# The side bank's copies on ScalarE: one step behind their products in place of two

## The chip, the cores and the metric

One core of a Trainium2 chip runs the kernel. The metric is the device time of one execution in microseconds; the figure before is the median of three runs. A profile is one more execution, taken with the hardware profiler.

## The reference

Sixteen images of 128 channels x 32 x 32 pass three blocks with residuals, all in float32:

```
x = x + scale(x) * gn(x)                 # group norm, then a per-channel gate from DCT sums (sigmoid)
t = tokens(x)                            # 1024 tokens x 128 channels an image
q, k, v, z = split(ln(t) @ W_qkv)        # 8 heads of 16
o1 = softmax(q k^T / 4) v                # per head, 1024 x 1024 scores
o2 = decay(|i - j|) z                    # fixed exponential decay, rows normalised
t = t + concat(o1, o2) @ W_out + b_out
t = t + moe(ln(t))                       # 8 experts, top 2, relu MLP 128 -> 256 -> 128
```

## The kernel before

The first and longest part handles the images one after the other in a loop over `it`, each iteration in 64 steps `s`. Every engine has its own program, written out in full, with the same loop and the same step numbers; semaphores alone tie them together. The second part, the experts, gathers tokens into blocks by expert and is not touched.

**What a step holds.** In step `s` of image `it`, TensorE issues the two scores of step `s + 1` (`scores`, L876), each with one half of a row of full scores of the next image for the maxima (`full_scores`, L855). In odd steps it then multiplies the exponentials with the values (`values`, L890); at a few even steps listed in `AT_VALUES` half of such a product is put off to there. Last comes a side product, if the step has one. ScalarE takes in step `s` the exponentials of its two scores (`weights`, L1167) and then what else is listed for the step. Each of the two scores has one PSUM bank, so score `i` of step `s + 1` waits for exponential `i` of step `s`. VectorE reduces the full scores to maxima (`maximum`, L1417) and does most of the small work.

**The side bank.** One PSUM bank is shared by all side products of an iteration, about thirty of them. `side_order` numbers them; a product waits until all those before it are read (`side_free`), and its reader waits for `side_ready`. At which step TensorE issues each is fixed:

- step 0, 2: two halves of the image after next are transposed to tokens (`turn_x`, L821), copied by `x_out` (L1117); VectorE takes statistics of these tokens (`moments_of`, L1407) and GpSimd normalises them in place
- step 6, 8: the attention output of the image before is transposed back (`back_o`, L905), copied by `back_o_out` (L1149)
- step 14, 16: the normalised tokens are transposed back (`back_n`, L828), copied by `norm_out` (L1121)
- step 18, 20 and 22, 24: q and k are projected, two halves each (`project`, L833); `projected` makes two copies of each half, one rounded (L1129) and, once that is written, one full (L1132)
- step 42, 44: the second residual is transposed (`turn_t2`, L917), copied by `t2_out` (L1155)
- step 54, 56, 58, 60: values and z (`values_and_z`, L841 and L845), copied by `vz_out` (L1139 and L1145)
- step 4, 48, 50, 52 (`turn_o`), 26, 57 (`turn_maxima`, L864), 32, 36 (`project_out`), 53 (logits) and 62 (`dispatch`): VectorE reads these in the same step

In iteration 0 the first four pairs stand later (`AT_PREP_LATE`); iteration -1 has no exponentials. At steps 0, 16, 32 and 48 ScalarE also copies the finished attention output of eight value products (`copy_o`, L1174), and at step 49 it applies the affine of a coming image (L1110).

**The lag.** ScalarE's copy of a product issued at step `s` stands in its program at step `s + LAG`, behind the exponentials of that step; `LAG` is 2, and the second half of k is copied after `LAG - 1`. VectorE's statistics of the four quarters stand at `LAG + 1 + quarter % 2` behind the product and wait for the copy.

**Who follows the copies.** GpSimd subtracts the rounded from the full q and k (`split`, L671), which waits for the second half's copies. Between the two splits and ahead of the first it sends tokens to their experts with eight scattered writes a batch (`send`, L708): first batch, split of q, second batch, split of k. SyncE then loads rows of q and k into stacked layouts; the first group of q is queued behind the load of the maxima of step 26 and waits for the scores up to step 32. VectorE's `shift` (L1425, L1426) turns maxima into the row that the scores subtract.

Of the kernel before, what the change touches and what calls it, by code (L numbers as in the profile page):

```python
# [91 lines left out]
AT_TURN_T2 = (42, 44)  # L92
# [4 lines left out]
AT_DISPATCH = 62  # L97

AT_VALUES = (10, 12, 28, 30, 38, 40, 46)
LAG = 2  # L100

LEAD = 40

# [102 lines left out]
def build(nc, a, out):  # L206
# [3 lines left out]
    with ExitStack() as ctx:  # L210
# [863 lines left out]
        def _(act):  # L1074
# [22 lines left out]
            def excite_late(n):  # L1097
                lo, hi = ROUNDS[1]
                rows, at = ((SPLITS, 10), (P, 11))[n - 5]
                act.wait_ge(side_ready, side_at["excite", 0, n] + 1)  # L1100
                act.activation(se[0:rows, at, lo:hi], ps[0:rows, SIDE_BANK, 0:hi - lo], ACT.Exp,
                               scale=-1.0).then_inc(setup_act, 1)
                act.wait_ge(setup_act, 2 + n - 4)
                act.sem_inc(side_free, 1)
# [3 lines left out]
            def affine(k):  # L1108
                act.wait_ge(x_in[k % X_BUFS], x_loads(k))
                act.activation(x_buf[k % X_BUFS], x_buf[k % X_BUFS], ACT.Identity, scale=slope[:, k:k + 1],  # L1110
                               bias=offset[:, k:k + 1]).then_inc(x1_done, 1)
# [49 lines left out]
            def weights(k, s):  # L1161
                u, p = divmod(s, 2)
                if p == 0 and k * UNITS + u >= 2:
                    act.wait_ge(value_done, k * UNITS + u - 1)
                for i in range(2):
                    act.wait_ge(score_ready, 2 * (k * STEPS + s) + i + 1)
                    act.activation(probs[:, u % 2, step_head(k, s, i), :], ps[:, E_BANK + i, :], ACT.Exp,  # L1167
                                   scale=DH ** -0.5).then_inc(exp_done, 1)

            def copy_o(k, n):  # L1170
                act.wait_ge(value_done, k * UNITS + (n + 1) * TILES)
                if k:
                    act.wait_ge(side_ready, side_at["turn_o", k - 1, n] + 1)
                act.activation(o_sb[n], ps[:, O_BANK, :], ACT.Copy).then_inc(o_copied, 1)  # L1174
# [16 lines left out]
            for it in range(-1, IMAGES + 1):  # L1191
                here, nxt, prep, post = 0 <= it < IMAGES, it + 1 < IMAGES, it + 2 < IMAGES, it >= 1
                at_turn, at_back, at_q, at_k = AT_PREP_LATE if it == 0 else AT_PREP
                at_vz, at_max0 = (AT_VZ, AT_MAX0) if it >= 0 else (AT_VZ_FIRST, AT_MAX0_FIRST)
                for s in range(STEPS):
                    if here:
                        weights(it, s)
                    if s == 0 and post:
                        copy_o(it - 1, 3)
                    if here and s in (16, 32, 48):  # L1200
                        copy_o(it, s // 16 - 1)
                    if it == IMAGES - 1 and s in AT_HIGH_W:
                        n = AT_HIGH_W.index(s)
                        act.wait_ge(w_raw_in, 32)
                        at, raw = ((W1H, w_in_raw), (W2H, w_out_raw))[n]
                        act.activation(w_parts[:, :, at:at + FF], raw.rearrange("p (e c) -> p e c", c=FF),
                                       ACT.Copy).then_inc(w_high, 1)
                    if it == 0 and s - LAG in AT_EXCITE[5:7]:
                        excite_late(AT_EXCITE.index(s - LAG))
                    if it == 0 and s == AT_AFFINE_LATE:  # L1210
                        act.wait_ge(setup_done, 3)
                        affine(2)
                    if s == AT_AFFINE and 0 <= it < IMAGES - 3:
                        affine(it + 3)
                    if prep and s - LAG in at_turn:
                        x_out(it + 2, at_turn.index(s - LAG))
                    if post and s - LAG in AT_BACK_O:
                        back_o_out(it - 1, AT_BACK_O.index(s - LAG))
                    if prep and s - LAG in at_back:
                        norm_out(it + 2, at_back.index(s - LAG))  # L1220
                    if prep and s - LAG in at_q:
                        projected("q", it + 2, at_q.index(s - LAG), q_f, q_parts)
                    for c, late in enumerate((LAG, LAG - 1)):
                        if prep and s == at_k[c] + late:
                            projected("k", it + 2, c, k_f, k_parts)
                    if post and s - LAG in AT_TURN_T2:
                        t2_out(it - 1, AT_TURN_T2.index(s - LAG))
                    if post and s == AT_GAP:
                        exp_gap(it - 1)
                    if nxt and s - LAG in at_vz:  # L1230
                        vz_out(it + 1, at_vz.index(s - LAG))
# [39 lines left out]
        def _(dve):  # L1271
# [280 lines left out]
            for it in range(-1, IMAGES + 1):  # L1552
                here, nxt, prep, post = 0 <= it < IMAGES, it + 1 < IMAGES, it + 2 < IMAGES, it >= 1
                at_turn, at_back, at_q, at_k = AT_PREP_LATE if it == 0 else AT_PREP
                at_vz, at_max0 = (AT_VZ, AT_MAX0) if it >= 0 else (AT_VZ_FIRST, AT_MAX0_FIRST)
                for s in range(STEPS):
                    for unit in max_units(it, s):
                        maximum(unit // STEPS, unit % STEPS)
                    if it < 0 and s == AT_MOMENTS:
                        aggregate(1)  # L1560
                    for n in (0, 1, 2, 3, 4, 7):
                        if it == 0 and s == AT_EXCITE[n]:
                            excite_late(n)
                    if it == 0 and s == AT_ROOT:
                        projection(1)
                    if it == 0 and s == AT_GATED:
                        sigmoid_small(1)
                    if it == 0 and s == AT_EXCITE[7] - 1:
                        sigmoid_wide(1)
                    if here and s == (AT_MAX1 if it else AT_MAX1_FIRST):  # L1570
                        shift(it, 1)
                    for quarter in range(4):
                        if prep and s == at_turn[quarter // 2] + LAG + 1 + quarter % 2:
                            if quarter == 0:
                                dve.wait_ge(n1_done, it + 2)
                            moments_of(x_tok, 0, quarter, side_at["turn_x", it + 2, quarter // 2], bn1_done)
                    if post and s == AT_TURN_O3:
                        scale_o(it - 1, 3)
                    if here and s in AT_FORWARD:
                        fade_forward(it, AT_FORWARD.index(s))  # L1580
                    if here and s in AT_BACKWARD:
                        fade_backward(it, AT_BACKWARD.index(s))
                    for c in range(HALVES):
                        if post and s == AT_OUT[c]:
                            add_attention(it - 1, c)
                    if nxt and s == at_max0:
                        shift(it + 1, 0)
                    if it == IMAGES - 1 and s == AT_BIAS:
                        bias_out()
                    for quarter in range(4):  # L1590
                        if post and s == AT_TURN_T2[quarter // 2] + LAG + 1 + quarter % 2:
                            if quarter == 0 and it >= 2:
                                dve.wait_ge(n2_done, it - 1)
                            moments_of(n2_row, 1, quarter, side_at["turn_t2", it - 1, quarter // 2], bn2_done)
                    if post and s == AT_LOGITS:
                        logits_out(it - 1)
                    if post and s in AT_PICK:
                        choose(it - 1, AT_PICK.index(s))
                    if here and s in AT_TURN_O:
                        scale_o(it, AT_TURN_O.index(s))  # L1600
                    if post and s == AT_DISPATCH:
                        places(it - 1)
                    if post and s == AT_GATES:
                        gates(it - 1)
# [107 lines left out]
```

## Time and profile before

| | us |
|---|---|
| median of 3 runs | 2412.41 |
| lowest, highest run | 2411.95, 2437.68 |
| span of the profiled execution | 2663.0 |
| TensorE, VectorE, ScalarE, GpSimd busy in it | 2213.5, 1836.0, 1494.7, 1021.2 |
| first score of image 1 to first score of image 2 | 107.05 |
| the same for image 6 | 118.92 |

The span runs from the first to the last instruction of the profiled execution; the profile has no other time for it. Times of rows count from the span's start. TensorE's matmuls are pipelined, so those next to one another overlap in their rows, and so do ScalarE's operations by some 0.1 us. A row with "x2" merges two instructions in a row and gives the time of both. PE is TensorE's matmuls, DVE VectorE, ACT ScalarE, POOL GpSimd; "q" behind an engine is its instruction sequencer.

### The profile page before, as it was taken

The page shows a single profiled execution, that of the slowest core. Times are in us where ns is not written, and L with a number is a line of the kernel's source. Part 1 is how long each engine was busy: PE and PEld are TensorE (multiplying, and loading weights), DVE is VectorE, ACT ScalarE, POOL GpSimd, SP SyncE. Part 2 cuts the span into 40 slices and gives each one's busy share as a digit, 9 for nine tenths or more (in the row PEclk, how much of TensorE's full clock was granted, in tenths as well). Part 3 has the DMA queues.
Part 4 walks back from the last instruction along what each step waited for, and adds up shares of the span by engine and source line. Part 5 has one row for each costly group of instructions (what it writes and reads, how often), then busy time and mean ns, then how long its engine had stood idle before and what let it go on. Part 6 is the DMA issues. An engine that isn't in the chain of part 4 may idle for free.

```text
span 2663.0 us, 35930 instructions
## 1 busy us (share of the span) xinstructions
PE 2213.5 (83%) x12448; PEld 985.6 (37%) x12448; DVE 1836.0 (69%) x2613; ACT 1494.7 (56%) x2897; POOL 1021.2 (38%) x1479
## 2 busy tenths in 40 slices
PE   2789998999989999998989999998897277676744
PEld 1333333333324333333434333333332255555633
DVE  5767887877878787888878778787731455555532
ACT  1147877767667676767767676766653033333320
POOL 2202224434241433424143432431404465655564
PEclk9969999989989898999999888898965588878765
DMA  5311223121222212122221212220102366555549
GB/s 167 55 25 25 36 55 89 34 49 40 45 51 51 58 29 54 36 47 48 56 59 29 53 36 47 43 55 26 49 1 93 121 231 191 168 161 168 167 139 345
DMA packets 100989, 215.11 MB, mean 81 GB/s; under 512 B 30224, under 2 KB 50392, under 8 KB 100376
## 3 DMA queue, kind: packets, MB, share of 16 engines
q1 hardware_dynamic: 78000, 166.96, 25.2%
q0 software_dynamic: 17280, 35.95, 3.9%
q10 hardware_dynamic: 5528, 9.91, 1.1%
q8 instruction: 99, 1.62, 0.3%
q14 instruction: 82, 0.67, 0.1%
HBM read 104.30 MB, written 61.23 MB: 62 GB/s over the span
## 4 chain that ended last, share of the span: by engine, by line
PE 63%; ACT 11%; another core or an unknown queue 7%; issue 7%; DMA 4%; POOL 4%; DVE 2%; SPq 1%; ACTq 1%; POOLq 0%; DVEq 0%
PE ps L876 27%; PE ps L890 19%; ACT region L1167 6%; PE ps L833 3%; DMA region<-y_dram 2%; PE ps L841 1%; PE ps L855 1%; PE ps L845 1%; PE ps L910 1%; PE ps L1019 1%; PE ps L1021 1%; POOL y_dram L763 1%; PE ps L923 1%; PE ps L899 1%
## 5 line engine op out<-in xcount | busy, mean ns | idle before, releaser
L1417 DVE TENSOR_REDUCE row_max<-ps 128x1 f32<-128x1024 f32 x1024 | 1235.4, 1216 | 347.2 <-PE ps L855 224.1
L1167 ACT ACTIVATE region<-ps 128x512 f32<-128x512 f32 x2048 | 1116.8, 596 | 566.1 <-PE ps L876 491.1
L876 PE MATMUL ps<-big 50*128 50x512 f32 x2048 | 889.8, 503 | 105.7 <-ACT region L1167 74.6
L855 PE MATMUL ps<-big 48*128 48x512 f32 x2048 | 887.7, 502 | 20.4 <-DMA big<-k_parts 14.8
L876 PEld LDWEIGHTS ps<-big 50*128 50x128 f32 x2048 | 361.2, 200 | 826.4 <-ACT region L1167 650.2
L890 PE MATMUL ps<-region 128*32 128x512 f32 (+1 forms) x4992 | 637.3, 586 | 0.7 <-ACT region L1167 0.7
L855 PEld LDWEIGHTS ps<-big 48*128 48x128 f32 x2048 | 362.7, 202 | 44.5 <-DVE row_max L1417 25.6
L763 POOL DMA_INDIRECT y_dram<-region x284 | 272.6, 960 | 201.5 <-ACT region L1251 123.0
L708 POOL DMA_INDIRECT xs_dram<-region,slot x256 | 249.7, 975 | 80.8 <-issue 71.7
L1019 PE MATMUL ps<-big 128*128 128x512 f32 x284 | 139.4, 491 | 110.9 <-DMA big<-w_dram 39.4
L693 POOL TENSOR_TENSOR region<-region 128x256 f32<-128x256 f32 x64 | 44.8, 732 | 446.1 <-DVE region L1463 446.1
L890 PEld LDWEIGHTS ps<-region 128*32 128x32 f32 x4992 | 102.4, 113 | 201.8 <-issue 200.4
L1243 ACT ACTIVATE region<-ps,big 128x512 f32<-128x512 f32 x71 | 49.0, 690 | 213.7 <-remote 132.1
L644 POOL TENSOR_TENSOR norm_v<-norm 128x8 f32<-128x8 f32 x32 | 6.8, 212 | 406.1 <-DVE norm L1407 406.1
L658 POOL TENSOR_TENSOR region<-region,norm_v 128x256 f32<-128x256 f32 x256 | 155.3, 638 | 6.6 <-POOL norm_v L652 2.9
L1634 DVE TENSOR_TENSOR big<-ps,big 128x512 fp32r<-128x512 f32 x71 | 48.9, 689 | 146.5 <-ACT big L1237 78.3
L1644 DVE TENSOR_SCALAR big<-ps,big 128x512 fp32r<-128x512 f32 x142 | 105.6, 744 | 62.8 <-remote 28.6
L1021 PE MATMUL ps<-big 128*128 128x512 f32 x284 | 127.9, 450 | 0.0
L1020 PE MATMUL ps<-big 128*128 128x512 f32 x284 | 127.8, 450 | 0.0
L1019 PEld LDWEIGHTS ps<-big 128*128 128x128 f32 x284 | 61.4, 216 | 148.4 <-ACT region L1243 60.5
L1647 DVE SCALAR_TENSOR_TENSOR big<-ps,big 128x512 fp32r<-128x512 f32 x142 | 106.6, 751 | 5.0
L1251 ACT ACTIVATE region<-ps,region 128x128 f32<-128x128 f32 x284 | 81.1, 374 | 27.5 <-remote 22.5
(182 smaller groups left out, 2019.2 us busy)
## 6 DMA issues: line engine op xcount, KB each, us to landing
big<-w_dram SPq DMA_DIRECT2D x71, 514.0 KB
big<-q_parts SPq DMA_DIRECT2D x384, 64.0 KB, 2.4
big<-k_parts SPq DMA_DIRECT2D x372, 64.0 KB, 2.4
region<-xs_dram SPq DMA_DIRECT2D x71, 264.0 KB
region<-y_dram SPq DMA_DIRECT2D x16, 1024.0 KB, 9.9
region<-in_x SPq DMA_DIRECT2D x28, 512.0 KB, 5.3
t_dram<-region SPq DMA_DIRECT2D x16, 512.0 KB, 3.4
out<-region ACTq DMA_DIRECT2D x16, 512.0 KB, 5.9
```

The costliest lines, as they stand in the source:

```text
L658: last = pool.tensor_tensor(some, some, v[:, row, t:t + 2].unsqueeze(2).broadcast_to([P, 2, P]), op)
L708: pool.indirect_dma_start(xs_dram[:, :], bass.IndirectOffsetOnAxis(ap=slot[:, n * TILES + t:n * TILES + t + 1], axis=0), n2_row[:, t, :], ...
L763: pool.indirect_dma_start(y_dram[:, :], bass.IndirectOffsetOnAxis(ap=xs[b % XS_BUFS][:, j, INDEX_COL:INDEX_COL + 1].bitcast(I32), axis=0), ...
L855: mm = pe.matmul(ps[:, M_BANK + 2 * (n % 2) + c, :], lane_rows(q_stack[k % 2], h, SHIFT_ROW)[:, t * P:(t + 1) * P], lane_rows(k_stack[k % ...
L876: pe.matmul(ps[:, E_BANK + i, :], lane_rows(k_stack[k % 2], h, STACK)[:, t * P:(t + 1) * P], lane_rows(q_stack[k % 2], h, STACK)[:, c * BA ...
L890: mm = pe.matmul(ps[32 * r:32 * r + 32, O_BANK, cols], v_aug[k % 2][:, t, g * GROUP + r, :], probs[:, u % 2, r, cols], start=(t == 0), sto ...
L1019: pe.matmul(dst, w[:, high_at:high_at + P], high, start=start, stop=False)
L1020: pe.matmul(dst, w[:, high_at:high_at + P], low, start=False, stop=False)
L1021: return pe.matmul(dst, w[:, low_at:low_at + P], high, start=False, stop=stop)
L1167: act.activation(probs[:, u % 2, step_head(k, s, i), :], ps[:, E_BANK + i, :], ACT.Exp, scale=DH ** -0.5).then_inc(exp_done, 1)
L1417: dve.tensor_reduce(row_max[:, h * TILES + t:h * TILES + t + 1], ps[:, at:at + 2, :], AX.XY, ALU.max).then_inc(max_done, 1)
L1647: dve.scalar_tensor_tensor(h_low[b % 2][f], src, w[:, NEG_B1 + f:NEG_B1 + f + 1], h_high[b % 2][f].bitcast(F32), ALU.max, ALU.subtract).th ...
```

## The change

Copies by ScalarE stand one step behind their product, at step `s + 1`, behind the exponentials of that step. The second half of k is copied one step behind, as before. VectorE's statistics get a constant of their own, 3, and so keep their steps. The exponentials of the late gate in iteration 0, which use `LAG` too, also come one step sooner.

```diff
-LAG = 2
+LAG, MOMENT_LAG = 1, 3
...
-                    for c, late in enumerate((LAG, LAG - 1)):
+                    for c, late in enumerate((LAG, LAG)):
                         if prep and s == at_k[c] + late:
                             projected("k", it + 2, c, k_f, k_parts)
...
-                        if prep and s == at_turn[quarter // 2] + LAG + 1 + quarter % 2:
+                        if prep and s == at_turn[quarter // 2] + MOMENT_LAG + quarter % 2:
...
-                        if post and s == AT_TURN_T2[quarter // 2] + LAG + 1 + quarter % 2:
+                        if post and s == AT_TURN_T2[quarter // 2] + MOMENT_LAG + quarter % 2:
```

## Rows read from the trace of the kernel before

**Rows 1.** The page's first line.

```profile
span 2663.0 us, 35930 instructions
```

**Rows 2.** Windows of images 1 and 6: busy us (instructions), granted clock, DMA share, GB/s.

```profile
core 0: us, PE busy (x) PEld busy (x) DVE busy (x) ACT busy (x) POOL busy (x), PEclk, DMA share, GB/s
273.97:381.02 107.05, 103.40 (x677) 39.78 (x678) 93.21 (x126) 82.17 (x155) 25.57 (x48) 0.98 0.22 41
849.21:968.13 118.92, 111.89 (x677) 41.42 (x678) 93.81 (x130) 82.83 (x155) 43.57 (x73) 0.90 0.22 46
```

**Rows 3.** Waits of TensorE: waiter <- releaser: us in total, times, longest.

```profile
PE ps L833 <- ACT region L1132: 15.1, 28, 1.3
...
PE ps L828 <- ACT region L1121: 9.0, 14, 0.8
PE ps L864 <- ACT region L1139: 8.7, 15, 0.6
```

**Rows 4.** Timeline of image 1, steps 7 to 9: start, us, instruction, [idle before].

```profile
285.50 0.39 PE L876 MATMUL ps<-big 50*128 50x512 f32 x1
...
285.83 0.66 PE L905 MATMUL ps<-ident,region 128*128 128x128 f32 x4
...
288.27 0.49 PE L876 MATMUL ps<-big 50*128 50x512 f32 x1
...
285.70 1.09 ACT L1167 ACTIVATE region<-ps 128x512 f32<-128x512 f32 x2 [0.70 <-PE ps L876]
287.00 1.09 ACT L1167 ACTIVATE region<-ps 128x512 f32<-128x512 f32 x2 [0.22 <-PE ps L876]
```

**Rows 5.** Timeline of image 1, steps 16 to 18, TensorE and ScalarE.

```profile
301.28 0.63 PE L828 MATMUL ps<-ident,region 128*128 128x128 f32 x4 [0.63 <-ACT region L1121]
...
302.18 0.49 PE L876 MATMUL ps<-big 50*128 50x512 f32 x1
...
300.55 0.59 ACT L1121 ACTIVATE region<-ps 128x512 f32<-128x512 f32 x1
```

**Rows 6.** Timeline of image 1, steps 22 to 25, TensorE and ScalarE.

```profile
312.07 1.12 PE L833 MATMUL ps<-region,wk 128*128 128x512 f32 x2 [0.46 <-ACT region L1132]
...
315.98 1.12 PE L833 MATMUL ps<-region,wk 128*128 128x512 f32 x2 [0.46 <-ACT region L1132]
...
313.72 1.09 ACT L1167 ACTIVATE region<-ps 128x512 f32<-128x512 f32 x2 [0.72 <-PE ps L876]
314.69 0.61 ACT L1129 ACTIVATE k_parts<-ps 128x512 fp32r<-128x512 f32 x1
315.33 0.60 ACT L1132 ACTIVATE region<-ps 128x512 f32<-128x512 f32 x1
315.82 1.08 ACT L1167 ACTIVATE region<-ps 128x512 f32<-128x512 f32 x2
317.14 0.60 ACT L1129 ACTIVATE k_parts<-ps 128x512 fp32r<-128x512 f32 x1 [0.24 <-PE ps L833]
```

**Rows 7.** Timeline of image 1, steps 57 and 58, TensorE, ScalarE and VectorE.

```profile
372.44 0.38 PE L864 MATMUL ps<-ident,row_max 128*32 128x128 f32 x2 [0.58 <-ACT region L1139]
...
371.69 0.60 ACT L1139 ACTIVATE region<-ps 128x512 f32<-128x512 f32 x1
...
371.00 1.23 DVE L1417 TENSOR_REDUCE row_max<-ps 128x1 f32<-128x1024 f32 x1
```

**Rows 8.** Timeline of image 6, steps 20 to 28, GpSimd and ScalarE.

```profile
884.34 0.96 POOL L708 DMA_INDIRECT xs_dram<-region,slot  x1 [0.30 <-issue]
890.17 2.79 POOL L671 TENSOR_TENSOR q_parts<-region,q_parts 128x256 fp32r<-128x256 f32 x4 [4.87 <-ACT region L1132]
...
893.73 1.06 POOL L708 DMA_INDIRECT xs_dram<-region,slot  x1 [0.28 <-POOL region L703]
...
902.69 0.96 POOL L708 DMA_INDIRECT xs_dram<-region,slot  x1 [0.30 <-issue]
...
885.51 0.60 ACT L1167 ACTIVATE region<-ps 128x512 f32<-128x512 f32 x1 [2.16 <-remote]
...
905.18 1.08 ACT L1167 ACTIVATE region<-ps 128x512 f32<-128x512 f32 x2 [0.75 <-remote]
```

## The prediction

> **What bounds the kernel now.** I read the page's head first, then the busy times of whole images, then who waits for whom, and last the timeline of single steps. The profiled execution spans 2663.0 us [rows 1]; the three unprofiled runs have a median of 2412.41, so the profile is 250.6 us (10.4%) longer than what is timed, and the page gives no other time of its own. A saving in the attention loop is counted in us against 2663.0 and carried in us to 2412.41, since the same steps run in both. The runs reach from 2411.95 to 2437.68, so 1% (24.1 us) is about what a measurement of this kernel can tell from no change.
>
> The windows over two images [rows 2] give the limit. In image 1, 107.05 us long, TensorE is busy for 103.4, VectorE for 93.2, ScalarE for 82.2. TensorE sets the pace, and ScalarE can hurt only where it makes TensorE wait. The waits of TensorE [rows 3] show three that the side bank causes: the projections wait 15.1 us for the second copy of the projection before (28 times), the second transposition of the normalised image 9.0 us for the copy of the first (14 times), and the transposition of the maxima 8.7 us for the copy of the second value product (15 times). Their sum, 32.8 us, is the most that a pure removal of these waits could give.
>
> **Where a single copy stands.** In TensorE's program a side product comes last in its step, and the scores of the next step but one come behind it. So the exponentials of that step cannot start before the product is done, and a copy that waits for the product has a place ready. One case [rows 4]: the product of step 6 runs from 285.83 to 286.49, the exponentials of step 7 start at 285.70 and take 1.09. A copy starts 0.97 behind its pair of exponentials (as 313.72 to 314.69 in [rows 6]), at 286.67, behind the product's end, and so waits for nothing. It pushes the exponentials of step 8 from 287.00 to 287.16 (0.49 from copy to exponential, 315.33 to 315.82 in [rows 6]). The first ends at 287.76 instead of 287.60, and the next score that needs it is issued at 288.27. That leaves 0.5 us of cover; without the cover each copy would cost 0.16. This holds for the copies of x, of the attention output, of the values and of the second residual: cost nothing, gain nothing. At steps 10 and 46 half of the value products are put off, the step is shorter, and the cover may fail. No row of mine shows that order; between 0 and the whole 0.16 each I take 0.07, near the lower end because most of the cover has to go first. Sum: a loss of 0.15 an image. A gain there is excluded, since TensorE waits for no copy in these steps.
>
> **Part 1, steps 15 to 17.** ScalarE's step 16 holds the copy of the finished output and, behind it, that of the first normalised half, which TensorE's second transposition awaits for 0.63 [rows 5]. With the change this copy stands at step 15, and the exponentials of step 17 take its place at 300.55. The second ends 1.09 later at 301.64, and 0.05 later (copy to product, 315.93 to 315.98 in [rows 6]) the second score of step 18 can go: 301.69 in place of 302.18. Gain 0.49; the exponential is the new limit, or it would be 0.63.
>
> **Part 2, the projections, steps 18 to 25.** Each needs two copies. Now the loop from one projection to the next is [rows 6]: 1.65 from its start to the exponentials behind it (312.07 to 313.72), 0.97 to the first copy, 0.64 to the second, 0.60 for that and 0.05 to the next projection, 3.91 in all, as measured (312.07 to 315.98). With the copies right behind the product the loop is another: 1.12 for the product, 0.04 to the first copy (317.10 to 317.14, where the kernel before already copies one step behind), 0.64 to the second copy, 0.49 to the exponentials, 1.08 for the pair, 0.05 to the second score, 0.33 from it to the product (285.50 to 285.83 in [rows 4]): 3.75. TensorE's wait for a copy turns into one of scores for exponentials. Gain 0.16 in each of three loops, 0.48. The last copy, that of the second k half, keeps its step.
>
> **Part 3, steps 56 to 59.** The transposition of the maxima in step 57 waits 0.58 for a copy that ScalarE makes in step 58 [rows 7]. The copy moves to step 57, and the transposition 0.58 up. VectorE's maximum ahead of the shift ends at 372.23, the transposition then at 372.24, so the shift and the z product behind it move by the same. I take 0.55, since the two ends are so close.
>
> VectorE's statistics keep their steps; their semaphore is only met earlier, and nobody waits for them longer. ScalarE's wait for a product has queued behind it only the exponentials, which need a later score. SyncE queues q's stack loads behind those of the maxima and behind step 32 of the scores, so an earlier copy starts no transfer earlier there. GpSimd does react, as told next.
>
> **The sum without stalls**: 0.49 + 0.48 + 0.55 - 0.15 = 1.37 an image. Images 1 to 13 have all parts: 17.8. Iteration 0 has parts 2 and 3 (1.0), iteration 14 part 3 and the loss (0.4). Together 19 us.
>
> **The sum with stalls.** Image 1 takes 107.05, image 6 118.92 at a granted clock of 0.90 in place of 0.98 [rows 2]. In ten of the images (3 to 8, 10 to 13) ScalarE stands for some 2 us or more ahead of the first exponential of step 21, with no event of the kernel to end it, and goes on when GpSimd's eight scattered sends are over: 885.51 against 885.30 [rows 8]. What is gained ahead of that (0.49 and the first loop) is then swallowed, and the loops behind it run at the lower clock, where no copy is what TensorE waits for, leaving 0.55 - 0.15 = 0.4 an image. Against this GpSimd waits 4.87 us for the second q copies [rows 8], which move from behind step 22's exponentials to behind step 21's, about 1.5 us up. Its second eight sends end at 903.65, and the second stall ends at 905.18; if it moves with them, 1.5 us more. So a stalled image gives 0.4 to 1.9, ten of them 4 to 19, and with the three others (4.1) and the ends (1.4) the sum is 9.5 to 24.5. The clean sum of 19 lies inside it, and I take it: 2412.4 - 19 = 2393 us (2644 in the profile's terms), the range of this case 2388 to 2403.
>
> The Trainium skill (Runtime: NRT & Kernel Launch, Instruction fetch mechanics) says that engines take their instructions in blocks of 256 and that crossing into the next is mostly hidden. By that rule the standing time should not be there: the sum would be the clean one, 19, the lower end of 9.5 would fall away and the second rival below with it. The 2.16 us in [rows 8] disagree with "mostly hidden", if a block is what ScalarE stood for, which no row here names. In its program the same instructions come ahead of that exponential before and after the change, in another order.
>
> **Rivals.** (1) The stalls shrink by more than the sends move, since the steps around them are freer and the clock falls less. For it: image 1 shows 11.9 us less than image 6. Against it: the sends are as many. If two us of these 11.9 go in ten images, on top of 19, the time is 2373 (2360 to 2388). (2) The stalls swallow everything but part 3: 14 times 0.4, under 9 us, 2403 to 2412. For it: the resumption within 0.2 us of the last send; against it: GpSimd's second batch does come earlier. (3) Slower: the second batch starts 8.4 us after the first ends (893.73 after 885.30, [rows 8]), with the change about 6.9. If an engine's instructions that arrive now in the last 1.5 us of that gap then arrive only behind the second batch, each stalled image gets one more stall. Its price is half of 11.9, 5.9 us, in ten images 59, less the 9 of the lower sum: 2462. It decides only if the arrival lies in these 1.5 us of 8.4, some 1 in 6, and then not in each image.
>
> **How the numbers follow.** Forecast 0.46, rival 1 0.26, rival 2 0.18, rival 3 0.10. The range from 2368 to 2412 takes in the first two rivals but for the lower tail of rival 1, and leaves out rival 3, about 0.17. Faster by over 1% is under 2388.3: rival 1 and a little of the forecast, 0.30. Slower by over 1% is rival 3, 0.10; the rest, 0.60, is within.
>
> **What the profile after would show.** Right: the transpositions of back_n and of the maxima wait no longer for copies; the projections' waits are gone, and scores wait longer for exponentials; the projections stand 3.75 apart in image 1, which shortens to about 105.7; GpSimd waits some 1.5 us less for q's copies. Wrong: image 1 as long as before, a new wait of ScalarE for products with TensorE idle behind it, or another stall between steps 21 and 30.

## The result and the profile after

The changed kernel has a median of 2408.21 us in 20 runs (2403.08 to 2423.93), the kernel before, run beside it, 2422.36 (2407.69 to 2437.68). The ratio is 0.9955, with a 95% interval from 0.9935 to 0.9974: 0.45% faster, some 11 us, 6 to 16. The forecast was faster by 19 us, 0.8%. So the sign and the range held, and the size did not: more than a third of the gain is missing. The sum of the prediction started from 2412.41, the median of three runs; twenty runs of the same kernel have 2422.36. So 2408.21 is only 4 us under that start, and the gain has to be read from the ratio.

The profiled execution of before behind [rows 1] was itself disturbed, so rows of after are compared below with a second profile of the unchanged kernel (run before_again), which spans 2428.0 us. The page's first line, after:

```profile
span 2404.7 us, 35930 instructions
```

The waits of TensorE, after (waiter <- releaser: us in total, times, longest), to be set against [rows 3]:

```profile
PE ps L876 <- ACT region L1167: 27.5, 67, 1.3
...
PE ps L855 <- DVE row_max L1417: 6.8, 15, 1.1
...
PE ps L833 <- ACT region L1132: 4.1, 4, 1.3
...
PE ps L828 <- ACT region L1121: 0.8, 1, 0.8
```

The same view of the unchanged kernel's second profile:

```profile
PE ps L833 <- ACT region L1132: 23.1, 45, 1.3
PE ps L876 <- ACT region L1167: 22.6, 46, 1.3
...
PE ps L828 <- ACT region L1121: 9.0, 14, 0.8
PE ps L864 <- ACT region L1139: 8.8, 15, 0.6
...
PE ps L855 <- DVE row_max L1417: 5.4, 12, 1.1
```

The three waits for the side bank are gone: 23.1 to 4.1, 9.0 to 0.8, and that of the transposed maxima (L864) is listed no longer. Only part of them comes back as longer waits of scores for exponentials (L876, 22.6 to 27.5) and for row maxima (L855, 5.4 to 6.8). The named waits therefore fall by 30 us, and the time falls by 11. The list cannot say where the rest went, since it counts only time in which the rows show TensorE idle. Windows can, over images 1 to 13, from the first score of image 1 to that of image 14 (us, then busy us and instructions of each engine, granted clock, DMA share, GB/s). Before:

```profile
core 0: us, PE busy (x) PEld busy (x) DVE busy (x) ACT busy (x) POOL busy (x), PEclk, DMA share, GB/s
266.57:1655.77 1389.20, 1338.64 (x8803) 522.37 (x8803) 1221.95 (x1674) 1067.17 (x2002) 551.22 (x924) 0.99 0.25 52
```

And after: images 1 to 13, then image 1, image 2, image 3, and steps 55 to 57 of image 2 and of image 3.

```profile
263.75:1641.46 1377.71, 1353.01 (x8803) 527.75 (x8803) 1213.23 (x1674) 1065.94 (x2002) 551.64 (x924) 0.98 0.25 52
263.75:370.90 107.15, 105.58 (x678) 41.27 (x678) 92.44 (x126) 82.05 (x155) 25.41 (x48) 0.97 0.22 41
370.90:474.99 104.09, 102.64 (x679) 39.99 (x679) 93.15 (x130) 81.93 (x155) 43.92 (x73) 1.00 0.30 73
474.99:582.07 107.08, 105.50 (x677) 41.40 (x678) 93.17 (x130) 82.03 (x155) 43.89 (x73) 0.97 0.25 51
459.66:464.82 5.16, 5.16 (x37) 2.99 (x36) 4.23 (x8) 3.75 (x7) 0.00 (x0) 1.00 0.01 2
563.72:571.91 8.19, 8.19 (x38) 4.48 (x38) 4.46 (x8) 3.85 (x7) 0.00 (x0) 0.58 0.01 2
```

The images shorten by 1389.20 - 1377.71 = 11.5 us, which is the measured change. But TensorE's busy time rises by 14.4 us with the same 8803 matmuls. Some 10 us of that are no work. They stand in steps 20 to 25, the projections; image 2 before, then after:

```profile
403.42:415.14 11.72, 10.34 (x55) 3.15 (x54) 9.33 (x10) 9.45 (x18) 8.25 (x11) 1.00 0.09 30
401.74:413.29 11.55, 11.11 (x56) 3.45 (x56) 8.56 (x10) 9.78 (x18) 9.51 (x13) 1.00 0.11 37
```

The idle time falls from 1.38 to 0.44 us and the steps shorten by 0.17. After, a score that waits for its exponential stands behind another score whose modelled end reaches up to it (rows of part 2 below), so a wait that was listed has become one that is not. The other source is the clock. Image 3 is 2.99 us longer than image 2, and 3.03 of that stand in three steps, 55 to 57, where the granted clock is 0.58 instead of 1.00; in the mean of the thirteen images these steps are 0.35 longer, 4.6 us in all. What the other steps add and take away cancels.

The starts of the first score of each step, averaged over images 1 to 13, say where each microsecond goes. A step here runs from the start of its first score to that of the next step's; TensorE issues that score in the step before of its program, so the logits of its step 53 lie in step 54 of the table. This table is worked out from the traces (us; "wide" is explained with the runs; steps not listed differ by no more than 0.02):

```
steps   before_again after norm_only proj_only vz_only before_wide after_wide after_wide_late
10-14      7.32       7.29    7.32     7.32     7.32      7.32       7.30       7.28
16-19      7.24       6.75    6.75     7.24     7.25      7.25       6.75       6.75
20-25     11.74      11.55   11.74    11.55    11.74     11.74      11.55      11.56
31-32      3.34       3.65    3.39     3.76     3.36      3.38       3.67       3.36
33-45     19.69      19.64   19.79    19.65    19.67     19.68      19.64      19.65
46-48      4.62       4.55    4.62     4.62     4.63      4.63       4.55       4.55
54         3.73       3.73    3.73     3.72     3.73      3.78       3.78       3.78
55-57      6.34       6.69    6.33     5.84     6.34      5.16       5.16       5.16
58-59      4.59       3.86    4.58     4.65     3.86      4.58       3.88       3.87
```

After against before: 0.49 (steps 16 to 19), 0.19 (20 to 25), 0.73 (58 to 59) and 0.15 in the small rows are gained, 0.31 (31 to 32) and 0.35 (55 to 57) are given back. The balance is 0.90 an image, 11.7 in thirteen, against the 11.5 of the windows.

### The profile page after: what moved, and what is told of

It is laid out like the page before. It is cut to its first block, busy times and chain, and to the rows that moved or that the text cites. A ratio compares the mean times of both kernels' runs of the same rounds, so it can differ in the third digit from the quotient of the medians.

```text
span 2404.7 us, 35930 instructions
## 1 busy us (share of the span) xinstructions
PE 2083.0 (87%) x12448; PEld 950.1 (40%) x12448; DVE 1831.8 (76%) x2613; ACT 1481.2 (62%) x2897; POOL 1023.5 (43%) x1479
## 4 chain that ended last, share of the span: by engine, by line
PE 63%; POOL 9%; issue 8%; ACT 7%; DMA 6%; DVE 4%; SPq 1%; ACTq 1%; POOLq 0%; DVEq 0%
PE ps L876 27%; PE ps L890 18%; POOL y_dram L763 6%; ACT region L1167 4%; PE ps L833 3%; DMA big<-w_dram 2%; DVE row_max L1417 2%; DMA y_dram<-region 2%; PE ps L855 2%; PE ps L841 2%; PE ps L845 2%; PE ps L910 1%; DMA region<-y_dram 1%; PE ps L923 1%; PE ps L899 1%
## 5 line engine op out<-in xcount | busy, mean ns | idle before, releaser
L876 PE MATMUL ps<-big 50*128 50x512 f32 x2048 | 856.5, 480 | 44.9 <-ACT region L1167 27.5
L855 PE MATMUL ps<-big 48*128 48x512 f32 x2048 | 851.3, 480 | 22.3 <-DMA big<-k_parts 14.9
L876 PEld LDWEIGHTS ps<-big 50*128 50x128 f32 x2048 | 346.8, 189 | 721.3 <-ACT region L1167 669.1
L890 PE MATMUL ps<-region 128*32 128x512 f32 (+1 forms) x4992 | 592.1, 547 | 0.7 <-ACT region L1167 0.7
L855 PEld LDWEIGHTS ps<-big 48*128 48x128 f32 x2048 | 348.0, 192 | 50.2 <-DVE row_max L1417 29.6
L1019 PE MATMUL ps<-big 128*128 128x512 f32 x284 | 124.3, 438 | 76.8 <-DMA big<-w_dram 75.8
L1020 PE MATMUL ps<-big 128*128 128x512 f32 x284 | 116.7, 411 | 0.0
L1021 PE MATMUL ps<-big 128*128 128x512 f32 x284 | 116.6, 410 | 0.0
L1019 PEld LDWEIGHTS ps<-big 128*128 128x128 f32 x284 | 55.7, 196 | 100.0 <-DMA big<-w_dram 88.5
L681 POOL TENSOR_TENSOR chosen<-pick 128x64 bf16<-128x64 f32 x16 | 5.1, 318 | 201.1 <-DVEq L1509 201.1
```

Source lines behind the costliest of these rows:

```text
L855: mm = pe.matmul(ps[:, M_BANK + 2 * (n % 2) + c, :], lane_rows(q_stack[k % 2], h, SHIFT_ROW)[:, t * P:(t + 1) * P], lane_rows(k_stack[k % ...
L876: pe.matmul(ps[:, E_BANK + i, :], lane_rows(k_stack[k % 2], h, STACK)[:, t * P:(t + 1) * P], lane_rows(q_stack[k % 2], h, STACK)[:, c * BA ...
L890: mm = pe.matmul(ps[32 * r:32 * r + 32, O_BANK, cols], v_aug[k % 2][:, t, g * GROUP + r, :], probs[:, u % 2, r, cols], start=(t == 0), sto ...
L1019: pe.matmul(dst, w[:, high_at:high_at + P], high, start=start, stop=False)
L1020: pe.matmul(dst, w[:, high_at:high_at + P], low, start=False, stop=False)
L1021: return pe.matmul(dst, w[:, low_at:low_at + P], high, start=False, stop=stop)
```

## Experiments

**Theory.** The shorter steps are there and add up. Two things give part of it back: behind the sixteen narrow matmuls of the gate's logits (sixteen rows of the trace, two for each of the eight matmuls that the program writes) the granted clock falls in some images (steps 55 to 57), and GpSimd's split of k, which now starts earlier, lies beside a scan of VectorE behind which the next row maximum stands in VectorE's program (steps 31 to 32). **Rivals:** the step gains are smaller than the trace suggests or do not add; the standing times of [rows 8] swallow them; the falls come from something other than the narrowness of those matmuls.

**before_again**, the unchanged kernel. Diff: none.

> The kernel before, unchanged, for a second profile: the first spans 2663.0 us, the changed kernel's 2404.7, so their traces are not alike in more than the change. Theory (clock): the steps of images 1 to 13 last as in the clean image of the first profile (step 17 1.92, steps 20 to 25 11.73, steps 58 and 59 4.59 us), the standing times at steps 21 and 29 are few, the span is some 2405 to 2435, and behind the gate logits TensorE's granted clock falls in fewer or shorter stretches (steps 55 to 57 about 6.1 us in the mean) than in the changed kernel (6.7). Rival (stalls): standing times at steps 21 and 29 recur in most images, and they are what differs from the changed kernel; then steps 55 to 57 are alike in both. Ratio 1.00.

Measured: 0.9987 [0.9958, 1.0017], median 2422.49 us, span 2428.0. There is no standing time ahead of steps 21 and 29 in images 2 to 13. It belonged to the one execution that [rows 1] shows, and the rival that it swallows the gain, and the part of the forecast built on it, fall. Each trace here is one execution; the ratios are from 6 to 20.

**vz_only, norm_only, proj_only**: one kind of copy alone is made one step behind its product, each other kind stays at two (k's second half at one). Each kind gets a constant of its own, which stands where `LAG` stood; only the constants are shown.

```diff
-LAG = 2
+LAG, MOMENT_LAG = 2, 3
+X_LAG, O_LAG, N_LAG, Q_LAG, K_LAG, T_LAG, V_LAG = 2, 2, 1, 2, (2, 1), 2, 2    # norm_only
+X_LAG, O_LAG, N_LAG, Q_LAG, K_LAG, T_LAG, V_LAG = 2, 2, 2, 1, (1, 1), 2, 2    # proj_only
+X_LAG, O_LAG, N_LAG, Q_LAG, K_LAG, T_LAG, V_LAG = 2, 2, 2, 2, (2, 1), 2, 1    # vz_only
```

> Only the copies of values and z one step behind, all else as before. Theory (by steps): step 58 lasts 1.86 in place of 2.62 and step 59 2.00 in place of 1.97, 0.73 us less in each of 15 images, 11 us; nothing else moves; if the lower clock in steps 55 to 57 costs as before, ratio 0.9955, and if it costs more, up to 0.999. Rival: this part is the whole saving of the change, and the rest (normalised image, projections) gives nothing: ratio 0.9955 and that of the others 1.000.

Measured: 0.9965 [0.9935, 0.9994], median 2416.58; images 1 to 13 take 1380.2 us, 9.0 less than before. Steps 58 to 59 go from 4.59 to 3.86, and no other group moves by more than 0.02: part 3 is worth 0.73 an image.

> Only the copies of the normalised image one step behind, all else as before. Theory (by steps): steps 16 to 19 last 6.75 in place of 7.24 us, 0.49 in each of 13 images, all other groups of steps as in the kernel before (20 to 25 11.74, 31 and 32 3.35, 58 and 59 4.58); 6 us, ratio 0.997, blurred by the lower clock in steps 55 to 57. Rival: TensorE's wait moves to the projections and steps 18 to 25 give it back; then 16 to 25 sum to 18.99 as before.

Measured: 1.0002 [0.9977, 1.0028], median 2422.03; images 1384.7 us, 4.5 less. Steps 16 to 19 lose 0.49 as worked out. The 0.05 and 0.10 more in steps 31 to 45 stand in image 12 alone (5.01 and 21.01 us, beside one more fall of the clock); the other twelve images keep 3.25 and 19.69. The ratio missed the expected 0.997: the 4.5 us are those of the trace, and the timed runs cannot tell them from nothing.

> Only the copies of the projections q and k one step behind, all else as before. Theory (by steps, and GpSimd beside VectorE): steps 20 to 25 last 11.55 in place of 11.74; GpSimd's second batch and its split of k come 1.9 us sooner, the split then runs beside VectorE's scan of step 30, which takes about 1.08 in place of 0.48, and steps 31 and 32 last 3.65 in place of 3.35: a loss of 0.1 an image, ratio 1.000 to 1.002. Rival: the longer steps 31 and 32 come from the rows of the maxima landing later because the images are shorter, not from the split; then 3.35 here.

Measured: 1.0007 [0.9984, 1.0030], median 2421.27; images 1386.3 us, 2.9 less. Steps 20 to 25 lose only 0.19, and steps 31 to 32 get 0.42 longer: in this trace the part by itself costs more than it saves, and the timed runs cannot tell it from nothing. The 2.9 us are there only because steps 55 to 57 stood at 5.84 in this trace. So the give-back in steps 31 to 32 comes with the copies of q and k.

**before_wide, after_wide**: the sixteen logit matmuls of step 53 take the gate's 8 columns eight times over, 64 columns, and VectorE reads one of the eight copies, so the logits are the same.

```diff
-        gate_c = sb("gate_c", [P, EXPERTS])
+        gate_c = sb("gate_c", [P, TILES, EXPERTS])
...
-                    mm = pe.matmul(ps[:, SIDE_BANK, t * EXPERTS:(t + 1) * EXPERTS], t2[:, t * P:(t + 1) * P], gate_c[:, :],
+                    mm = pe.matmul(ps[:, SIDE_BANK, t * TILES * EXPERTS:(t + 1) * TILES * EXPERTS], t2[:, t * P:(t + 1) * P],
+                                   gate_c[:, :, :].rearrange("p r e -> p (r e)"),
...
```

> The kernel before, with the gate logits' right-hand side repeated to 64 columns (eight copies of the same eight, of which VectorE reads one), so that TensorE has more columns to work on in the same sixteen matmuls of step 53. Theory (clock): the matmuls keep their 0.11 us spacing, as those of 128 columns do in the value projections, the granted clock no longer falls in steps 55 to 57, these last 5.2 us in place of about 6.1, some 0.9 in each of 14 images: 13 us faster, ratio 0.994 to 0.996. Rival (stalls): the clock there is not what costs; ratio 0.999 to 1.001.

> The changed kernel with the same widened logits. Theory (clock): what the change saves in the steps (1.5 us an image by the two traces, some 20 in all) is there, and the lower clock in steps 55 to 57 gave half of it back; without that, images 2 to 13 last 104.0 to 104.4 us, steps 55 to 57 5.2, and the time is 20 us under that of the kernel before with the same edit: ratio to the kernel before 0.985 to 0.988. Rival (stalls): what was given back is lost elsewhere, and the difference of the two widened kernels is the same 11 us as between the two kernels: ratio 0.995.

Measured: before_wide 0.9944 [0.9923, 0.9964], median 2414.42, images 1374.9 us; after_wide 0.9859 [0.9821, 0.9898], median 2388.95, images 1359.2 us. before_wide is shorter than the kernel before although it does more work. After, image 3, steps 54 to 57, timeline (start, us, instruction):

```profile
561.83 1.95 PE L923 MATMUL ps<-gate_c,region 128*128 128x8 f32 x16
564.42 2.08 PE L841 MATMUL ps<-wvz,region 128*128 128x128 f32 x8
566.42 0.79 PE L876 MATMUL ps<-big 50*128 50x512 f32 x1
567.58 1.93 PE L890 MATMUL ps<-region 128*32 128x512 f32 x8
```

The same stretch of after_wide:

```profile
563.39 2.00 PE L923 MATMUL ps<-gate_c,region 128*128 128x64 f32 x16
565.99 1.16 PE L841 MATMUL ps<-wvz,region 128*128 128x128 f32 x8
567.07 0.50 PE L876 MATMUL ps<-big 50*128 50x512 f32 x1
567.73 1.07 PE L890 MATMUL ps<-region 128*32 128x512 f32 x8
```

The sixteen matmuls take as long with 64 columns as with 8 (2.00 against 1.95). Behind the narrow ones the same eight value rows take 2.08 instead of 1.16, eight others 1.93 instead of 1.07, nearly twice, as at 1.2 GHz instead of 2.4. The windows of after_wide say the same of images 1 to 13, and of steps 55 to 57 of image 3:

```profile
267.65:1626.82 1359.17, 1333.57 (x8801) 517.68 (x8802) 1213.21 (x1674) 1064.91 (x2002) 551.86 (x924) 1.00 0.25 53
565.32:570.48 5.16, 5.16 (x37) 2.99 (x36) 4.23 (x8) 3.75 (x7) 0.00 (x0) 1.00 0.02 3
```

Granted clock 1.00, 5.16 us in place of 8.19. In the four traces with widened logits (these two, after_wide_late and norm_vz_wide) steps 55 to 57 show no fall in any of images 1 to 13; in the nine without, they are longer than 5.2 us in 1 to 10 of the thirteen. With the falls out of both, the change makes 0.9859/0.9944 = 0.9915, and 15.7 us in images 1 to 13, against 0.9955 and 11.5 with them. The falls are shown as the place of a loss in both kernels. That the change makes them more frequent is not shown. It rests on two traces after (6.69 and 6.56, falls in 10 and 9 images of 13) against one before (6.34, 6 images); norm_only, proj_only and vz_only have 8, 5 and 9, and the disturbed profile of the kernel before has 8. The intervals of the wide and the plain pair overlap.

**norm_vz_wide**: before_wide with the copies of the normalised image and of the values at one step, the projections' left at two.

```diff
+X_LAG, O_LAG, N_LAG, Q_LAG, K_LAG, T_LAG, V_LAG = 2, 2, 1, 2, (2, 1), 2, 1
```

> The kernel before with widened logits, and only the copies of the normalised image and of values and z one step behind; the projections and all others two. Theory (by steps): steps 16 to 19 6.75, 20 to 25 11.74, 31 and 32 3.35, 46 to 48 4.62, 58 and 59 3.86; against the widened changed kernel 0.19 and 0.07 more and 0.3 less an image, so no difference that can be told: ratio to the kernel before 0.985 to 0.987. Rival: the single copies of x, attention output and second residual, put at nothing, or the projections carry much of the saving; then 0.989 or more.

Measured: 0.9875 [0.9846, 0.9905], median 2393.56, images 1361.0 us. The ratio lies between the expectation (0.985 to 0.987) and the rival (0.989 or more), and its interval takes in both. The images are within 2 us of those of after_wide, and steps 31 to 32 stay at 3.38: in the traces, moving q and k earlier brings 0.19 and costs 0.29 there.

**after_wide_late**: after_wide, and GpSimd starts the split of k only once the first score of step 32 has been issued and completed.

```diff
                 if it + 2 < IMAGES:
+                    if it >= 0:
+                        pool.wait_ge(score_ready, 2 * (it * STEPS + STEPS // 2) + 1)
                     split(it + 2, 1)
```

> The changed kernel with widened logits, and GpSimd's split of k held until the first score of step 32 is done. Theory (GpSimd beside VectorE): the scan of step 30 takes 0.48 again, steps 31 and 32 last 3.35 in place of 3.67, 0.3 less in each of 13 images, 4 us under the widened changed kernel: ratio to the kernel before 0.982 to 0.985. Rival: the wait there is for the rows of the maxima, whose landing does not depend on the split; then 3.67 and 0.986.

Measured: 0.9883 [0.9853, 0.9913], median 2392.82, images 1355.3 us, 3.9 less than after_wide; steps 31 to 32 at 3.36. The steps came as expected, the ratio did not: 0.982 to 0.985 lies outside the interval. So the 3.9 us are shown in one trace, image by image, and the timed runs do not confirm them. Steps 30 to 32 of image 6 before (before_again), VectorE's two scans and GpSimd's split of k:

```profile
852.81 0.48 DVE L1463 TENSOR_TENSOR_SCAN region<-fade,tail,region 128x128 f32<-128x128 f32 x1
855.46 1.06 DVE L1463 TENSOR_TENSOR_SCAN region<-fade,region 128x128 f32<-128x128 f32 x1
...
854.09 2.97 POOL L671 TENSOR_TENSOR k_parts<-region,k_parts 128x256 fp32r<-128x256 f32 x4
```

After, with the score that follows:

```profile
843.92 1.10 DVE L1463 TENSOR_TENSOR_SCAN region<-fade,tail,region 128x128 f32<-128x128 f32 x1
847.19 0.47 DVE L1463 TENSOR_TENSOR_SCAN region<-fade,region 128x128 f32<-128x128 f32 x1
...
843.95 2.96 POOL L671 TENSOR_TENSOR k_parts<-region,k_parts 128x256 fp32r<-128x256 f32 x4
...
846.20 0.50 PE L855 MATMUL ps<-big 48*128 48x512 f32 x1 [0.47 <-DVE row_max L1417]
```

And after_wide_late:

```profile
832.93 0.48 DVE L1467 TENSOR_TENSOR_SCAN region<-fade,tail,region 128x128 f32<-128x128 f32 x1
835.58 0.94 DVE L1467 TENSOR_TENSOR_SCAN region<-fade,region 128x128 f32<-128x128 f32 x1
...
834.81 2.23 POOL L671 TENSOR_TENSOR k_parts<-region,k_parts 128x256 fp32r<-128x256 f32 x3 [1.91 <-PE ps L878]
```

Whichever scan lies beside the split takes twice its time. Before, that is the second one, which nobody awaits at once. After, the split starts earlier against the steps and meets the first one, and TensorE's score of step 32 waits 0.47 for the row maximum behind it. Held back, it meets the second again. The groups by line and shape (count | busy us, mean ns) say it for the whole run of before_again:

```profile
L1463 DVE TENSOR_TENSOR_SCAN region<-fade,region 128x128 f32<-128x128 f32 x112 | 60.7, 542 | 0.7 <-DVE bias_tab L1525 0.6
L1463 DVE TENSOR_TENSOR_SCAN region<-fade,tail,region 128x128 f32<-128x128 f32 x16 | 7.7, 484 | 0.6
...
L671 POOL TENSOR_TENSOR q_parts<-region,q_parts 128x256 fp32r<-128x256 f32 x60 | 43.3, 753 | 65.1 <-ACT region L1132 65.1
```

and after:

```profile
L1463 DVE TENSOR_TENSOR_SCAN region<-fade,region 128x128 f32<-128x128 f32 x112 | 54.5, 487 | 0.7 <-DVE bias_tab L1525 0.6
L1463 DVE TENSOR_TENSOR_SCAN region<-fade,tail,region 128x128 f32<-128x128 f32 x16 | 12.4, 776 | 0.6
...
L671 POOL TENSOR_TENSOR q_parts<-region,q_parts 128x256 fp32r<-128x256 f32 x60 | 41.9, 736 | 39.1 <-ACT region L1132 38.8
```

The scans together are even a little shorter (68.4 to 66.9 us), but the sixteen on the path, the first of each image, rise from 484 to 776 ns. The last row is the cause upstream: GpSimd waits 65.1 us for q's copies before and 38.8 after. The Trainium skill (GPSIMD Engine Reference, Specifications) says that GpSimd shares its interfaces to SBUF with VectorE and contends with VectorE instructions that have two SBUF inputs. The scan reads two, and the rows agree: 1.10 beside the split, 0.48 without it.

**before_split, after_split**: the logit matmuls are issued in two halves, eight rows behind each half of the value products of step 53, to see whether spreading the narrow work does what widening it does. `gate_logits` takes the tiles of its half; the part that calls it:

```diff
...
+                    if here and post and s == AT_LOGITS:
+                        values(it, s // 2, 0)
+                        gate_logits(it - 1, range(TILES // 2))
+                        values(it, s // 2, 1)
+                        gate_logits(it - 1, range(TILES // 2, TILES))
+                    elif here and s % 2:
...
```

> The kernel before, with the sixteen narrow logit matmuls of step 53 issued in two halves, half of that step's value products ahead of each; nothing is widened. Theory (clock): what lets the granted clock fall in steps 55 to 57 is the unbroken row of narrow matmuls of 1.9 us; broken in two the fall is rarer, steps 55 to 57 last 5.2 to 5.6 us in the mean in place of 6.3, about 10 us faster, ratio 0.995 to 0.997. Rival: only the columns in sum count, not how they are spread; then 6.3 and 1.000.

> The changed kernel with the same split of the logits. Theory (clock): steps 55 to 57 last 5.2 to 5.6 us in place of 6.7, and the difference from the split kernel before comes to the steps' own 1.5 less the 0.3 at steps 31 and 32, 1.2 us in each of 13 images, some 16 us: ratio to the kernel before 0.987 to 0.990. Rival (only columns count): the falls stay, 6.7, ratio 0.995 to 0.996.

Measured: before_split 0.9999 [0.9962, 1.0037], median 2420.63, images 1382.0 us; after_split 0.9972 [0.9941, 1.0002], median 2414.11, images 1380.5 us. Step 54 becomes 0.3 longer (4.00 and 4.03 for 3.73). Steps 55 to 57 take 5.28 in before_split (a fall in 1 image of 13) and 6.40 in after_split (in 6). Both ratios missed their expectations (0.995 to 0.997, 0.987 to 0.990); the first met its own in the steps of its trace alone, an execution 7 us under the median of its runs. So the narrow matmuls still bring falls in halves, and widening them is the one edit that ended the falls. Whether halves make them rarer stays open, with one trace of each kernel.

**after_again**, the changed kernel a second time. Diff: none.

> The changed kernel once more, for a second trace of its falls of the clock. Theory: steps 55 to 57 last over 6.3 us in the mean of images 1 to 13 again (the kernel before and three parts of the change showed 5.8 to 6.3), the other groups of steps repeat to 0.05 us. Rival (chance): the mean of 6.7 was this one execution, and the second is at or under 6.3. Ratio 0.995 to 0.996 in either case.

Measured: 0.9968 [0.9935, 1.0001], median 2412.96, images 1378.1 us, steps 31 to 32 at 3.75 (3.62 without image 12, where the clock fell once more) and 55 to 57 at 6.56. Both give-backs recur.

## Why the prediction was off in size

**What bounds the kernel** was right. TensorE sets the pace, and the three waits named in [rows 3] are those that go. But the granted clock of 0.98 in the window of image 1 [rows 2] was read as a given. It had a place: steps 55 to 57 of that image last 6.67 us instead of 5.16, and 1.5 us is more than the 1.37 that the whole change was to bring. Nor are the 32.8 us of the three waits "the most" that their removal could give: in the undisturbed profile they are 40.9, and part 3 gave back more than its wait.

**The cover of the single copies** held, better than costed. In the steps put down for a loss of 0.15 (10 and 46), steps 10 to 14 shorten by 0.03 (most of it in image 5) and 46 to 48 by 0.07. "A gain there is excluded" was wrong. With one kind moved alone, steps 46 to 48 stay at 4.62 or 4.63, so their gain comes with the copies that have no run of their own (x, attention output, second residual); why was not pursued.

**Part 1** was right to the last digit, 0.49. Image 2 after, steps 15 to 18, TensorE and ScalarE, answering to [rows 5]:

```profile
397.50 0.66 PE L828 MATMUL ps<-ident,region 128*128 128x128 f32 x4
398.61 0.49 PE L876 MATMUL ps<-big 50*128 50x512 f32 x1
...
395.24 0.60 ACT L1121 ACTIVATE region<-ps 128x512 f32<-128x512 f32 x1
397.47 1.08 ACT L1167 ACTIVATE region<-ps 128x512 f32<-128x512 f32 x2
```

The copy is done at 395.84, the transposition has no wait, and the second score of the next step goes at 398.61, 0.06 behind the pair of exponentials (397.47 + 1.08). The limit is the exponential, as said.

**Part 2** was mis-sized: 0.48 forecast, 0.19 measured. Image 2 after, steps 19 to 21, answering to [rows 6]:

```profile
400.69 1.12 PE L833 MATMUL ps<-region,wq 128*128 128x512 f32 x2
...
403.62 0.50 PE L876 MATMUL ps<-big 50*128 50x512 f32 x1
...
404.11 0.49 PE L876 MATMUL ps<-big 50*128 50x512 f32 x1
...
404.54 1.13 PE L833 MATMUL ps<-region,wq 128*128 128x512 f32 x2
...
401.85 0.60 ACT L1129 ACTIVATE q_parts<-ps 128x512 fp32r<-128x512 f32 x1 [0.21 <-PE ps L833]
402.48 0.60 ACT L1132 ACTIVATE region<-ps 128x512 f32<-128x512 f32 x1
402.98 2.27 ACT L1167 ACTIVATE region<-ps 128x512 f32<-128x512 f32 x4
```

The loop is the predicted one: product, two copies (401.85, 402.48), exponentials (402.98), second score (404.11), next product. It takes 404.54 - 400.69 = 3.85, not 3.75. The last link, score to product, is 0.43 where 0.33 was taken from a transposition in [rows 4]; the score there took 0.39 us, this one, which had waited, takes 0.49. A gain of 0.06 in each of three loops in place of 0.16 is 0.18: 0.10 us too little in one link was two thirds of this term. The first score starts at 403.62 and ends, as modelled, at 404.12, and the second starts at 404.11: it waits for its exponential, yet no idle time shows.

**Part 3** was undersized, 0.73 measured for 0.55. Image 2 after, steps 57 to 59, answering to [rows 7]:

```profile
465.48 1.06 PE L890 MATMUL ps<-region 128*32 128x512 f32 x8
466.37 0.38 PE L864 MATMUL ps<-ident,row_max 128*32 128x128 f32 x2
...
464.93 0.60 ACT L1139 ACTIVATE region<-ps 128x512 f32<-128x512 f32 x1 [0.24 <-PE ps L841]
```

The copy is done at 465.53. The transposition starts at 466.37, 0.17 ahead of the modelled end of the products in front of it (465.48 + 1.06). The idle 0.58 of [rows 7] was counted from such an end, so it left out this overlap of matmuls: 0.58 + 0.17 = 0.75, near the 0.73.

**GpSimd's reaction** was seen, and its size: it waits (65.1 - 38.8) / 15 = 1.75 us less an image for q's copies, against 1.5 forecast. It was counted only as a gain. Its split moves too, and what it meets there was not asked; it costs 0.31 an image, 4 us.

**The sum of 19** is the step that failed. It was taken for the time, as if nothing behind the freed steps could react. The terms for the parts come to 1.41 plus 0.15 in place of 1.37. Missing are minus 0.31 (split beside scan) and minus 0.35 (clock in steps 55 to 57), two terms that stood at nothing without a reason: VectorE was looked at for its statistics alone, and the clock was a given. By the traces the first is the change's doing: it comes with q and k (proj_only), stays away without them (norm_vz_wide) and goes when the split is held (after_wide_late). Of the second only the place is shown. With both taken out, after_wide_late against before_wide, images 1 to 13 shorten by 1374.9 - 1355.3 = 19.6 us, where the sum without stalls had 17.8 for the same images.

**The sum with stalls and the rivals** rested on the standing times of [rows 8]. They are not in the second profile of the unchanged kernel, nor after. So the rival that they shrink, the one that they swallow the gain, and the one that they multiply had nothing to act on. The time came within the second rival's (2403 to 2412) by another cause, and by luck: the start of the sum lay 10 us under the median of twenty runs. The sign "image 1 as long as before" appeared as well (107.15 after, 107.05 in [rows 2]) and did not mean what it was to mean: steps 55 to 57 of that image take 8.22 us after against 6.67, and the rest of it is 1.45 us shorter. The prediction weighed the Trainium skill's remark (Runtime: NRT & Kernel Launch, Instruction fetch mechanics) that crossing into the next block of instructions is mostly hidden against the 2.16 us of [rows 8]; the second profile of the same program has none of those standing times, so no row of it speaks against the remark, and what ScalarE stood for in that one execution stays open.

**What stays open**: whether the change itself makes the falls of the clock more frequent, or the difference of 0.35 is chance between traces; and, since the timed runs do not show it, what holding the split back is worth outside that one trace. The best versions are after_wide, 1.4% faster than the kernel before, and after_wide_late and norm_vz_wide at 1.2%, not told apart from it.

## What to carry to other kernels

When a copy moves earlier, follow the next engine that starts on it to the place where it now runs, and look at what it shares there: an engine off the path can slow one that is on it. Price a removed wait by the loop that is left, not by the wait: of the 30 us that left the list, 11 left the time. Where a window's granted clock is under 1.00, find the steps in which it falls before pricing anything else: repeating the columns of sixteen narrow matmuls cost 0.05 us a time and gave the kernel before 0.56%, the change under study 0.45%. And take a second profile when the first is a tenth longer than the timed runs, before its standing times become terms of a sum.

## What the runs showed of the hardware that was not expected

Sixteen f32 matmuls of 128x128 with 8 columns take 1.95 us and with 64 columns 2.00. Behind the first the granted clock fell in 10 of 13 images of the changed kernel, in image 3 to 0.58 over three steps (5.16 us became 8.19); behind the second it stayed at 1.00 there in all thirteen images of four traces. And a 128x128 f32 scan took 1.10 us beside GpSimd's split and 0.48 alone.
